# The start of a fused two-layer attention and feed-forward kernel: an opening phase for eight tiles instead of 64, with the rest of x and mask fetched and prepared inside layer 0

## Chip, cores and metric

The kernel runs on one core of one Trainium2 chip. The metric is the device time of one execution in microseconds (us), and the median of several runs is compared. A core has TensorE (PE in the profile, PEld for its weight loads), VectorE (DVE), ScalarE (ACT), GpSimd (POOL), SyncE (SP, which here only issues DMAs) and 16 DMA engines that all queues share.

## What is computed

Two layers on x, 128 sequences of 64 tokens with 128 features. Each layer adds a gated cross-attention (16 heads of 8, keys and values from a context of the same shape) and a gated feed-forward part: a mixture of 64 experts in layer 0, a network quantised to four bits in layer 1.

```python
x = x + tanh(g_xattn[0]) * attn0(layernorm(x), ctx, ctx, mask, w_q, w_k, w_v, w_o)
x = x + tanh(g_ffn[0])   * moe(layernorm(x), gate_w, gate_bias, ...)   # 6 of 64 experts per token
x = x + tanh(g_xattn[1]) * attn1(layernorm(x), ctx, Wq, bq, Wk, bk, Wv, bv)
x = x + tanh(g_ffn[1])   * fp4_ffn(layernorm(x), w_gate, w_up, w_down)

def layernorm(x):                        # no learned scale
    return (x - x.mean()) / sqrt(x.var() + 1e-5)
# attn0: scores = where(mask == 0, -1e9, q @ k.T / sqrt(8)); softmax; @ v; @ w_o
```

What the change touches is the first layernorm's mean and 1/sqrt(var + eps) for every token, and the mask, an int32 per query and key, which becomes a bf16 bias of 0 or -1e30.

## The kernel before

The 8192 tokens lie as T = 64 tiles of 128 tokens (two sequences), one token per partition, and x stays in SBUF as `x_all` for the whole kernel. The program is a row of phases, each a block in which every engine has its own instruction list. Between two blocks stands a barrier of all five engines: no engine starts the next block before the last one has ended its list of this one. [...]

**`setup_phase`** (L946 to L1025) is the first block. SyncE issues all of x as four DMAs of 1 MB (L970) and all of mask as one of 2 MB (L972). ScalarE issues the constants and 16 small arrays, the weights of both attention layers among them (L986), waits for all 16, and computes two tiny results from them (L988, L989). VectorE takes `bn_stats` of each of the 64 tiles as x lands (L1007), makes mean and variance of all 64 in seven small instructions, each of which waits for the one before it (L1011 to L1019), and turns the whole mask into `bias` (L1024). GpSimd raises the variances of the first eight tiles (`EARLY`) to the power -1/2 (L980).

**`attention_phase`** for layer 0 is the second block. GpSimd raises the other 56 variances first (L387). Then every engine runs software-pipelined steps s = 0, 1, 2, ...: in step s, tile s is normalised ahead (`norm_first`, L623, which writes `xn`), tile s-1 is projected to q, k and v (L459 to L463, `k_sb` L865), tile s-2 gets its scores: the bias comes in by a matmul (L408), then q times k (L416), the row maxima on VectorE (`neg_max`, L853), their subtraction on TensorE (L426) and the exponential on ScalarE. Tile s-3 is transposed and multiplied by v, and tile s-4 gets its result added to x and its new statistics. In steps 5, 7, 9, ... GpSimd makes `rstd` of two tiles (L351), which the second layernorm of step 6 and later waits for. From step 10 on come the router's instructions on VectorE, and from step 15 the indirect DMAs on GpSimd. The context of a tile is fetched two steps ahead by two SyncE DMAs (`cx`, L341). The first 20 steps are written out, later ones run in loops.

Each engine works strictly in the order of its list, so an instruction put ahead of another on VectorE delays it unless VectorE would have waited there anyway.

## Time and profile before

| | us |
|---|---|
| median of three runs (1817.0, 1821.45, 1822.61) | 1821.45 |
| the profiled execution, its own time | 1819.3 |
| its span, first to last instruction | 1817.6 |
| the opening block, to the last engine's end in it | 24.3 |
| first `xn` of layer 0 starts | 26.07 |

The span holds the opening block, attention of layer 0 (whose last indirect DMA starts at 581 us), routing tables and experts (last tile fetched at 951 us), attention of layer 1 (last context fetched at 1506 us) and the last feed-forward part. Only the first some 100 us are touched by the change. In the rows further down, a timeline row reads: start, duration, engine, line, operation, output<-inputs with their shapes, count, and in brackets how long the engine had been idle before and what ended that. A "q" behind an engine's name marks an instruction of its sequencer, such as the issue of a DMA.

### The profile page before, as it was taken

Reading aid. Unit: us, or ns where it says so; the run is one execution under the profiler, and the core shown is the slowest. Engines: PE = TensorE matmul, PEld = TensorE weight load, DVE = VectorE, ACT = ScalarE, POOL = GpSimd, SP = SyncE. Lnnn points to the kernel's source line nnn. Section 1 sums busy time; section 2 is a strip of 40 time slices with the busy share of each in tenths; the row PEclk is TensorE's granted clock in tenths of the full one; section 3 lists DMA queues with packets and bytes.
Section 4 is the critical chain, followed back from the end, with each engine's and each line's share of the span. In section 5 each row is a group of like instructions: output and inputs, shape, how many; then the busy total and the mean of one; then the engine's idle time right before and its main releaser. Section 6 shows DMA issues by size and latency. Waiting matters only on the chain. (4 is left out here: it accounts for less than half of the span.)

```text
span 1817.6 us, 45911 instructions
## 1 busy us (share of the span) xinstructions
PE 1394.5 (77%) x11754; PEld 974.5 (54%) x11755; DVE 1401.2 (77%) x4640; ACT 750.1 (41%) x1835; POOL 1148.1 (63%) x1257
## 2 busy tenths in 40 slices
PE   3988888888883918999992578888877786677666
PEld 1655555555552517888881345555544454455445
DVE  5687877877876518888885677787777776999997
ACT  1555455455451204555551244433444344333332
POOL 2017777777776763444445777777777761788885
PEclk9999899899895859999996687777888778888998
DMA  5412222222211945777772222222222220000000
GB/s 175 114 25 66 64 60 64 61 59 65 64 54 41 277 123 158 214 217 218 217 209 78 64 67 65 65 62 65 64 65 64 63 56 7 9 15 17 14 17 21
DMA packets 218821, 155.53 MB, mean 86 GB/s; under 512 B 93955, under 2 KB 201861, under 8 KB 217861
## 3 DMA queue, kind: packets, MB, share of 16 engines
q0 software_dynamic: 31744, 65.08, 12.2%
q1 hardware_dynamic: 116724, 46.18, 9.4%
q10 hardware_dynamic: 70288, 43.52, 8.2%
q8 instruction: 28, 0.46, 0.1%
q14 instruction: 37, 0.30, 0.1%
HBM read 87.55 MB, written 67.11 MB: 85 GB/s over the span
## 5 line engine op out<-in xcount | busy, mean ns | idle before, releaser
L380 POOL DMA_INDIRECT rows<-rows_out,slot x384 | 370.1, 964 | 131.1 <-issue 106.3
L368 POOL DMA_INDIRECT rows_in<-to_send,slot x324 | 315.6, 974 | 105.7 <-issue 104.8
L449 PEld LDWEIGHTS pt_ps<-const_sb,probs 128*128 128x128 f32 x1024 | 118.1, 151 | 229.3 <-issue 223.0
L449 PE MATMUL pt_ps<-const_sb,probs 128*128 128x128 f32 x1024 | 179.6, 302 | 66.2 <-ACT probs_t L582 65.3
L659 DVE SCALAR_TENSOR_TENSOR x_all<-rows,weights,x_all 128x128 f32 (+1 forms) x384 | 133.4, 347 | 121.3 <-DMA rows<-rows_out,slot 118.6
L1252 POOL DMA_DIRECT2D xin<-rows_in x224 | 120.8, 539 | 164.0 <-issue 152.0
L853 DVE TENSOR_REDUCE neg_max<-score_ps 128x8 bf16<-128x512 f32 x256 | 169.5, 685 | 34.0 <-PE score_ps L416 33.0
L612 ACT ACTIVATE probs<-score_ps 128x512 f32<-128x512 f32 x256 | 142.8, 595 | 113.5 <-PE score_ps L426 110.3
L416 PE MATMUL score_ps<-k_sb,q_sb 64*64 64x512 f32 x1024 | 179.0, 778 | 0.0
L490 PE MATMUL b_ps<-v_sb,probs_t 128*64 128x18 f32 x4096 | 171.3, 218 | 6.3 <-ACT probs_t L602 0.2
L490 PEld LDWEIGHTS b_ps<-v_sb,probs_t 128*64 128x64 f32 x4096 | 146.5, 143 | 39.6 <-issue 22.7
L582 ACT ACTIVATE probs_t<-pt_ps 128x512 f32<-128x512 f32 x128 | 76.4, 597 | 175.3 <-PE pt_ps L449 175.2
L1265 PE MATMUL gu_ps<-wgu_sb,xt_sb 128*128 x896 | 131.9, 291 | 3.4 <-ACT xt_sb L1306 1.9
L1355 DVE COPY wd_now<-wd_sb 64x128 f32 x448 | 106.5, 238 | 30.6 <-issue 24.9
L351 POOL TENSOR_TENSOR rstd<-var_eps,minus_half 128x2 f32<-128x2 f32 x64 | 46.7, 730 | 125.4 <-DVE var_eps L641 125.0
L1265 PEld LDWEIGHTS gu_ps<-wgu_sb,xt_sb 128*128 128x128 f32 x896 | 110.6, 194 | 21.2 <-issue 14.9
L426 PE MATMUL score_ps<-neg_max,ident_b 128*128 128x512 bf16 x256 | 92.2, 416 | 34.0 <-DVE neg_max L853 33.8
L1706 PE MATMUL f_y_ps<-w_dn,f_hqt 128*128 128x128 f32 (+1 forms) x384 | 62.4, 323 | 69.2 <-DVE x_all L1806 65.3
L602 ACT ACTIVATE probs_t<-pt_ps 128x512 f32<-128x512 f32 x128 | 76.4, 597 | 50.3 <-PE pt_ps L449 47.2
L1706 PEld LDWEIGHTS f_y_ps<-w_dn,f_hqt 128*128 128x128 f32 (+1 forms) x384 | 55.7, 228 | 76.8 <-issue 41.3
L1273 PE MATMUL xt_ps<-const_sb,xin 128*128 128x128 f32 x448 | 68.6, 277 | 35.2 <-DMA xin<-rows_in 35.2
L868 DVE SCALAR_TENSOR_TENSOR k_sb<-proj_ps,bk_sb,const_sb 128x512 f32<-128x512 f32 x128 | 95.3, 747 | 0.0
(237 smaller groups left out, 3294.4 us busy)
## 6 DMA issues: line engine op xcount, KB each, us to landing
rows_out<-yout ACTq DMA_DIRECT2D x112, 256.0 KB, 2.7
cx<-in_ctx SPq DMA_DIRECT2D x256, 64.0 KB
xin<-rows_in SPq DMA_DIRECT2D x224, 64.0 KB, 2.0
xin<-rows_in POOLq DMA_DIRECT2D x224, 64.0 KB, 2.8
rows<-rows_out,slot POOLq DMA_INDIRECT x384
rows_in<-to_send,slot POOLq DMA_INDIRECT x324, 2.2
x_all<-in_x SPq DMA_DIRECT2D x4, 1024.0 KB, 9.9
rows_in<-zeros ACTq DMA_DIRECT2D x4, 1024.0 KB, 5.7
```

The source lines that it names most:

```text
L368: pool.indirect_dma_start(M["rows_in"][:, :], bass.IndirectOffsetOnAxis(ap=slot[:, s.k % 4, j:j + 1], axis=0), to_send[:, s.k % 4, :], Non ...
L380: pool.indirect_dma_start(rows[:, s.k % 2, j, :], None, M["rows_out"][:, :], bass.IndirectOffsetOnAxis(ap=slot4[:, s.k % 4, j:j + 1], axis ...
L416: mm = pe.matmul(score_ps[64 * c:64 * c + 64, b, r, :], q_sb[half, b ^ 1, 64 * c:64 * c + 64], k_sb[half, b ^ 1, c, :, :], start=(layer == ...
L449: mm = pe.transpose(pt_ps[:, c, :], probs[:, (s.k - 1) % 2, (4 * r + c) * P:(4 * r + c + 1) * P], ident)
L490: mm = pe.matmul(PV[64 * c:64 * c + 64, 18 * g:18 * g + 18], probs_t[:, (s.k) % 2, g, 64 * c:64 * c + 64], v_sb[:, (s.k - 2) % 4, c, g, :, ...
L612: nc.scalar.activation(probs[:, b, 512 * r:512 * r + 512], score_ps[:, b, r, :], ACT.Exp)\
L659: v.scalar_tensor_tensor(out=xt, in0=rows[:, b, n - 1, :], scalar=at_tile(M["weights"], t)[:, n - 1:n], in1=xt, op0=ALU.mult, op1=ALU.add) ...
L853: v.tensor_reduce(neg_max[:, b, HH * r:HH * r + HH], score_ps[:, b, r, :].rearrange("p (h k) -> p h k", k=S), AX_X, ALU.max, negate=True). ...
L1252: pool.dma_start(xin[:, s.k % 4, u, :], M["rows_in"][bass.ds(r, P), :])\
L1265: mm = pe.matmul(gu_ps[:, b, u, :], xt_sb[:, b ^ 1, u, :], wgu[:, bass.ds(e, 1), :].rearrange("p a d -> p (a d)"), start=True, stop=True)
L1355: ins = v.tensor_copy(wd_sb[rows, b, u // 2, :], wd[rows, bass.ds(e, 1), :].rearrange("p a d -> p (a d)"))
L1706: mm = pe.matmul(y_ps[:, P * u:P * u + P], hqt[0:f1 - f0, b ^ 1, u, j, :], w_dn[0:f1 - f0, j, :], start=(j == 0), stop=(j == 2))
```

## The change

The opening block now handles tiles 0 to 7 only. SyncE issues x and mask of these tiles and nine small arrays that nobody needs at once (`later`, with a semaphore of their own). ScalarE issues the constants, layer 0's four weights and three tiny arrays (`first`). VectorE takes statistics, variance and bias of eight tiles. GpSimd, after its power for the eight tiles, waits for `first` and issues the rest in 14 DMAs: seven of x (eight tiles, 512 KB each), seven of mask (256 KB each).

In layer 0's steps VectorE now makes the statistics of the other 56 tiles, four before and four in the middle of each of the steps 0, 1, 2 (tiles 8 to 31) and 4 to 7 (tiles 32 to 63), and the seven instructions of the variance at the start of steps 3 and 8. GpSimd raises 24 variances ahead of its work for step 5 and 32 ahead of that for step 11, and in between, right after the 24, turns 56 tiles of mask into bias in one instruction of 128x3584. The new waits are: VectorE for x in steps 0 and 4 and for the powers in steps 7 and 18, TensorE for the bias in step 10 and for the `later` arrays in step 6. The integer mask and the statistics lie in the room of the expert weights `wgu`, which are loaded after this phase.

```diff
@@ -38,6 +38,8 @@
 U = 4
 EARLY = 8
+X_CHUNKS = [(8, 32), (32, 64)]
+LATER = 9
...
+            def first_powers(j):
+                lo, hi = X_CHUNKS[j]
+                pool.wait_ge(M["var_done"], 2 + j)
+                nc.gpsimd.tensor_tensor(M["rstd0"][:, lo:hi, :], M["var0"][:, lo:hi, :],
+                                        M["minus_half"][:, 0:1].unsqueeze(1).to_broadcast([P, hi - lo, 1]),
+                                        ALU.pow).then_inc(rstd0_ready, 1)
             def body0(s):
+                if s.const and s.s in (4, 10):
+                    first_powers(s.s // 10)
+                if s.const and s.s == 4:
+                    pool.wait_ge(M["mask_in"][1], 16 * (T - EARLY) // EARLY)
+                    bias_of(nc.gpsimd, M, EARLY, T).then_inc(bias_done, 1)
...
-            if layer == 0:
-
-                nc.gpsimd.tensor_tensor(M["rstd0"][:, EARLY:T, :], M["var0"][:, EARLY:T, :],
-                                        M["minus_half"][:, 0:1].unsqueeze(1).to_broadcast([P, T - EARLY, 1]),
-                                        ALU.pow).then_inc(rstd0_ready, 1)
...
+                if layer == 0 and s.const and s.s == EARLY + 2:
+                    pe.wait_ge(bias_done, 1)
...
+                if layer == 0 and s.const and s.s == NORM:
+                    pe.wait_ge(M["later_in"], 16 * LATER)
...
-                    if s.const and s.s == EARLY:
-                        dve.wait_ge(rstd0_ready, 1)
+                    for j, (lo, _) in enumerate(X_CHUNKS):
+                        if s.const and s.s == min(lo, FIRST_LOOP - 1):
+                            dve.wait_ge(rstd0_ready, j + 1)
...
+            def rest_of_setup(s, half):
+                if not s.const:
+                    return
+                for j, (lo, hi) in enumerate(X_CHUNKS):
+                    first = 4 * j
+                    steps = (hi - lo) // EARLY
+                    if first <= s.s < first + steps:
+                        if s.s == first and half == 0:
+                            dve.wait_ge(M["x_in"][j + 1], 16 * steps)
+                        t0 = lo + EARLY * (s.s - first) + EARLY // 2 * half
+                        for t in range(t0, t0 + EARLY // 2):
+                            v.bn_stats(M["stats0"][:, t, :], M["x_all"][:, t, :]).then_inc(M["stats_done"], 1)
+                    if s.s == first + steps and half == 0:
+                        dve.wait_ge(M["stats_done"], hi)
+                        first_variances(v, then, M, lo, hi).then_inc(M["var_done"], 1)
+                if s.s == PICK and half == 0:
+                    dve.wait_ge(M["later_in"], 16 * LATER)
             def body(s):
                 b = s.k % 2
+                if layer == 0:
+                    rest_of_setup(s, 0)
...
+                if layer == 0:
+                    rest_of_setup(s, 1)
...
+def first_variances(v, then, M, lo, hi):
+    stats0, apart = (M[n][:, lo:hi, :] for n in ("stats0", "apart"))
+    even, odd = stats0[:, :, 1:2], stats0[:, :, 4:5]
+    mean0, var0 = M["mean0"][:, lo:hi, :], M["var0"][:, lo:hi, :]
+    then(v.tensor_tensor(mean0, even, odd, ALU.add))
+    then(v.tensor_scalar(mean0, mean0, 0.5, None, ALU.mult))
+    then(v.tensor_tensor(apart, even, odd, ALU.subtract))
+    then(v.scalar_tensor_tensor(out=apart, in0=apart, scalar=0.25, in1=apart, op0=ALU.mult, op1=ALU.mult))
+    then(v.tensor_tensor(var0, stats0[:, :, 2:3], stats0[:, :, 5:6], ALU.add))
+    then(v.scalar_tensor_tensor(out=var0, in0=var0, scalar=1.0 / D, in1=apart, op0=ALU.mult, op1=ALU.add))
+    return v.tensor_scalar(var0, var0, EPS, None, ALU.add)
+def bias_of(v, M, lo, hi):
+    return v.tensor_scalar(M["bias"][:, lo:hi, :], M["mask_int"][:, lo:hi, :], 0.0, MASKED, ALU.is_equal, ALU.mult)
...
-        small = [(g_sb[:, 0:2], A["g_xattn"].partition_broadcast(P)), (g_sb[:, 2:4], A["g_ffn"].partition_broadcast(P)),
-                 (bq_sb[:, :], A["bq"]), (M["bk"][:, :], A["bk"]), (M["bv"][:, :], A["bv"].partition_broadcast(P)),
-                 (M["gate_bias"][:, :], A["gate_bias"].partition_broadcast(P)), (M["gate_w"][:, :], A["gate_w"]),
+        first = [(M["w"][0][n][:, :], A[f"w0{n}"]) for n in "qkvo"]
+        first += [(g_sb[:, 0:2], A["g_xattn"].partition_broadcast(P)),
+                  (g_sb[:, 2:4], A["g_ffn"].partition_broadcast(P)), (bq_sb[:, :], A["bq"])]
+        later = [(M["gate_w"][:, :], A["gate_w"]), (M["gate_bias"][:, :], A["gate_bias"].partition_broadcast(P)),
+                 (M["bk"][:, :], A["bk"]), (M["bv"][:, :], A["bv"].partition_broadcast(P)),
                  (M["sgu"][:, :], A["sgu"]), (M["sd"][:, :], A["sd"])]
-        small += [(M["w"][layer][n][:, :], A[f"w{layer}{n}"]) for layer in range(2) for n in M["w"][layer]]
+        later += [(M["w"][1][n][:, :], A[f"w1{n}"]) for n in M["w"][1]]
...
-            for j in range(4):
-                sp.dma_start(M["x_all"][:, j * Q4:(j + 1) * Q4, :], A["x"][:, j * Q4:(j + 1) * Q4, :])\
-                    .then_inc(x_in[j], 16)
-            sp.dma_start(mask_sb[:, :, :], A["mask"]).then_inc(mask_in, 16)
+            sp.dma_start(M["x_all"][:, 0:EARLY, :], A["x"][:, 0:EARLY, :]).then_inc(M["x_in"][0], 16)
+            sp.dma_start(M["mask_int"][:, 0:EARLY, :], A["mask"][:, 0:EARLY, :]).then_inc(M["mask_in"][0], 16)
+            for dst, src in later:
+                sp.dma_start(dst, src).then_inc(M["later_in"], 16)
         @block.gpsimd
         def _(pool):
             nc.gpsimd.memset(M["zeros"][:, :], 0.0).then_inc(made, 1)
             nc.gpsimd.memset(half[:, :, :], -0.5).then_inc(made, 1)
             pool.wait_ge(made, 2)
-            pool.wait_ge(var_done, 1)
-            nc.gpsimd.tensor_tensor(M["rstd0"][:, 0:EARLY, :], var0[:, 0:EARLY, :], half[:, :, :], ALU.pow).then_inc(rstd_done, 1)
+            pool.wait_ge(M["var_done"], 1)
+            nc.gpsimd.tensor_tensor(M["rstd0"][:, 0:EARLY, :], M["var0"][:, 0:EARLY, :], half[:, :, :], ALU.pow)\
+                .then_inc(rstd_done, 1)
+            pool.wait_ge(first_in, 16 * len(first))
+            for j, (lo, hi) in enumerate(X_CHUNKS, 1):
+                for t in range(lo, hi, EARLY):
+                    pool.dma_start(M["x_all"][:, t:t + EARLY, :], A["x"][:, t:t + EARLY, :]).then_inc(M["x_in"][j], 16)
+            for t in range(EARLY, T, EARLY):
+                pool.dma_start(M["mask_int"][:, t:t + EARLY, :], A["mask"][:, t:t + EARLY, :])\
+                    .then_inc(M["mask_in"][1], 16)
...
+            dve.wait_ge(M["x_in"][0], 16)
+            for t in range(EARLY):
+                v.bn_stats(M["stats0"][:, t, :], M["x_all"][:, t, :]).then_inc(M["stats_done"], 1)
+            dve.wait_ge(M["stats_done"], EARLY)
+            first_variances(v, then, M, 0, EARLY).then_inc(M["var_done"], 1)
             dve.wait_ge(const_in, 16)
...
-            v.tensor_scalar(M["bias"][:, :, :], mask_sb[:, :, :], 0.0, MASKED, ALU.is_equal, ALU.mult)
+            dve.wait_ge(M["mask_in"][0], 16)
+            bias_of(v, M, 0, EARLY)
```

GpSimd's list at the border of the two blocks, with the semaphores that an instruction waits for. L974 and L943 open and close the first block, L344 opens the second; `barrier_...` is the barrier. Before:

```order
L976 MEMSET zeros 128x128
L977 MEMSET half 128x8
L980 ISA
L980 TENSOR_TENSOR rstd<-var,half 128x8 [waits var_done,made]
L943 UNCONDITIONAL_BRANCH
L344 UNCONDITIONAL_BRANCH [waits barrier_Pool_Activation_PE_DVE_SP_gather]
L387 TENSOR_TENSOR rstd<-var,minus_half 128x56
L351 TENSOR_TENSOR rstd<-var_eps,minus_half 128x2 [waits n_xn2_0,ln_chain_0] x5
L368 DMA rows_in<-to_send,slot 524288x128 [waits slotted_0,zeroed,staged_0]
```

After:

```order
L1041 TENSOR_TENSOR rstd<-var,half 128x8 [waits var_done,made]
L1046 DMA x_all<-in_x 128x1024 [waits first_in]
L1046 DMA x_all<-in_x 128x1024 x6
L1048 DMA wgu_sb<-in_mask 128x512 x7
L1008 UNCONDITIONAL_BRANCH
L346 UNCONDITIONAL_BRANCH [waits barrier_Pool_Activation_PE_DVE_SP_gather]
L361 TENSOR_TENSOR rstd<-var,minus_half 128x24 [waits var_done]
L1003 ISA
L1003 TENSOR_SCALAR bias<-wgu_sb 128x3584 [waits mask_in1]
L353 TENSOR_TENSOR rstd<-var_eps,minus_half 128x2 [waits n_xn2_0,ln_chain_0] x3
L361 TENSOR_TENSOR rstd<-var,minus_half 128x32 [waits var_done]
L353 TENSOR_TENSOR rstd<-var_eps,minus_half 128x2 [waits n_xn2_0,ln_chain_0] x2
```

The 14 DMA issues stand ahead of the barrier, and the bias conversion stands between the 24 powers and the `rstd` of step 5.

VectorE's list in steps 0 to 3 of layer 0 (`k_sb` closes a step's middle, `neg_max` first comes in step 2). Before:

```order
L934 MEMSET top_0 128x4x2
L623 TENSOR_SCALAR xn<-x_all,mean,rstd 128x128 x3
L865 TENSOR_TENSOR k_sb<-proj_ps,const_sb 128x1024
L623 TENSOR_SCALAR xn<-x_all,mean,rstd 128x128
L853 TENSOR_REDUCE neg_max<-score_ps 128x8 x2
L865 TENSOR_TENSOR k_sb<-proj_ps,const_sb 128x1024
L623 TENSOR_SCALAR xn<-x_all,mean,rstd 128x128
L853 TENSOR_REDUCE neg_max<-score_ps 128x8 x2
```

After, the first two steps and the middle of step 2:

```order
L862 BN_STATS wgu_sb<-x_all 128x6 [waits x_in1,set_v_0]
L862 BN_STATS wgu_sb<-x_all 128x6 x3
L637 TENSOR_SCALAR xn<-x_all,mean,rstd 128x128 [waits turned_ps_0] x2
L862 BN_STATS wgu_sb<-x_all 128x6 x8
L637 TENSOR_SCALAR xn<-x_all,mean,rstd 128x128 [waits turned_ps_0]
L862 BN_STATS wgu_sb<-x_all 128x6 x4
L911 TENSOR_TENSOR k_sb<-proj_ps,const_sb 128x1024 [waits scored_0,qv_ready_0]
L862 BN_STATS wgu_sb<-x_all 128x6 x4
L637 TENSOR_SCALAR xn<-x_all,mean,rstd 128x128 [waits turned_ps_0]
L897 TENSOR_REDUCE neg_max<-score_ps 128x8 [waits scored_0,shifted_0]
L897 TENSOR_REDUCE neg_max<-score_ps 128x8 [waits scored_0]
L862 BN_STATS wgu_sb<-x_all 128x6 x4
```

Four statistics stand ahead of the very first `xn` and wait for GpSimd's first three DMAs; four more stand between `neg_max` and `k_sb` of step 2.

## Rows read from the trace of the kernel before

**Rows 1.** The page, its first line.

```profile
span 1817.6 us, 45911 instructions
```

**Rows 2.** Windows: stretch, length, busy us (instructions) per engine, TensorE clock, DMA share, GB/s.

```profile
0.00:10.00 10.00, 0.00 (x0) 0.01 (x1) 3.42 (x20) 0.00 (x0) 0.45 (x7) 1.00 0.73 250
10.00:20.00 10.00, 0.00 (x0) 0.00 (x0) 9.82 (x50) 0.62 (x1) 0.00 (x0) 1.00 1.01 410
```

**Rows 3.** Timeline of the opening block and of the start of layer 0.

```profile
0.90 1.92 SPq L970 DMA_DIRECT2D x_all<-in_x  x4
6.19 3.19 DVE L1007 BATCH_NORM_STATS2 stats<-x_all 128x6 f32<-128x128 f32 x16 [4.98 <-DMA x_all<-in_x]
...
19.52 0.27 DVE L1011 TENSOR_TENSOR mean<-stats 128x64 f32<-128x64 f32 x1
...
21.53 2.39 POOL L980 TENSOR_TENSOR rstd<-var,half 128x8 f32<-128x8 f32 x1 [20.39 <-DVE var L1019]
21.57 2.32 DVE L1024 TENSOR_SCALAR bias<-mask_sb 128x4096 bf16<-128x4096 int32 x1
24.00 0.20 ACT L988 ACTIVATE tanh_g<-g_sb 128x4 f32<-128x4 f32 x1 [3.33 <-DMA w1v_sb<-in_w1v]
...
24.58 9.27 POOL L387 TENSOR_TENSOR rstd<-var,minus_half 128x56 f32<-128x56 f32 x1 [0.65 <-POOLq L943]
...
26.07 0.60 DVE L623 TENSOR_SCALAR xn<-x_all,mean,rstd 128x128 f32<-128x128 f32 x2
```

**Rows 4.** One timeline row, and DMA issues to 24.5 us: KB, us to landing.

```profile
1.36 0.45 ACTq L986 DMA_DIRECT2D g_sb<-in_g_xattn  x1
...
g_sb<-in_g_xattn ACTq DMA_DIRECT2D x1, 1.0 KB, 9.3
g_sb<-in_g_ffn ACTq DMA_DIRECT2D x1, 1.0 KB, 11.3
```

**Rows 5.** Timeline of GpSimd's first indirect DMA, and of two direct ones later.

```profile
126.94 0.16 DVE L837 CAST slot<-slot_f 128x6 uint32<-128x6 f32 x1
...
128.17 1.21 POOL L368 DMA_INDIRECT rows_in<-to_send,slot  x1 [10.19 <-issue]
...
129.68 0.96 POOL L368 DMA_INDIRECT rows_in<-to_send,slot  x1 [0.30 <-issue]
...
676.57 1.12 POOL L1252 DMA_DIRECT2D xin<-rows_in  x2 [0.37 <-issue]
```

**Rows 6.** Timeline of the first steps of layer 0.

```profile
27.37 0.79 PE L459 MATMUL proj_ps<-turned,w0q_sb 128*128 128x128 f32 x2 [0.37 <-ACT turned L590]
...
30.32 1.23 DVE L865 TENSOR_TENSOR k_sb<-proj_ps,const_sb 128x1024 f32<-128x1024 f32 x1 [2.93 <-ACT v_sb L577]
...
39.19 0.46 PE L459 MATMUL proj_ps<-turned,w0q_sb 128*128 128x128 f32 x2 [0.83 <-DVE k_sb L865]
...
47.30 0.34 DVE L623 TENSOR_SCALAR xn<-x_all,mean,rstd 128x128 f32<-128x128 f32 x1
...
49.74 1.29 DVE L853 TENSOR_REDUCE neg_max<-score_ps 128x8 bf16<-128x512 f32 x2 [2.11 <-PE score_ps L416]
...
61.16 0.70 POOL L351 TENSOR_TENSOR rstd<-var_eps,minus_half 128x2 f32<-128x2 f32 x1 [27.32 <-DVE var_eps L641]
```

**Rows 7.** Groups of GpSimd instructions by form: busy us, mean ns, idle before.

```profile
L1692 POOL TENSOR_TENSOR f_ht<-f_ht 128x704 f32<-128x704 f32 x32 | 53.5, 1673 | 9.8 <-DVE f_ht L1802 9.8
...
L1694 POOL TENSOR_TENSOR f_hq<-f_ht,f_hk 128x704 f32<-128x704 f32 x32 | 44.3, 1386 | 2.5
...
L1520 POOL TENSOR_TENSOR f_xq<-f_xt,f_xk 128x256 f32<-128x256 f32 x32 | 19.8, 620 | 2.5
```

**Rows 8.** Timeline of the last phase, and line L1798: min/median/max ns.

```profile
1705.23 1.67 POOL L1692 TENSOR_TENSOR f_ht<-f_ht 128x704 f32<-128x704 f32 x1
...
1706.15 0.79 DVE L1798 TENSOR_SCALAR f_var<-f_mv 128x2 f32<-128x2 f32 x1
...
L1798 DVE TENSOR_SCALAR f_var<-f_mv x32: 158/784/791, 1534.4 to 1772.9; 128x2 f32<-128x2 f32 x32
```

More of the change, by code:

```diff
@@ L300, in attention_phase @@
             seen = M["seen"]
-            rstd0_ready = sem("rstd0_ready")
+            rstd0_ready, aggr_done, bias_done = (sem(n) for n in ("rstd0_ready", "aggr_rest", "bias_done"))
             n_xn2 = ev("n_xn2", NORM)
@@ L984, in _ @@
             act.dma_start(M["const"][:, :], A["const"]).then_inc(const_in, 16)
-            for dst, src in small:
-                act.dma_start(dst, src).then_inc(small_in, 16)
-            act.wait_ge(small_in, 16 * len(small))
+            for dst, src in first:
+                act.dma_start(dst, src).then_inc(first_in, 16)
+            act.wait_ge(first_in, 16 * len(first))
             nc.scalar.activation(M["tanh_g"][:, :], g_sb[:, :], ACT.Tanh)
@@ L1022, in _ @@
             v.tensor_copy(M["tri_b"][:, :], M["const"][:, C_TRI:C_TRI + P])
-            dve.wait_ge(mask_in, 16)
-            v.tensor_scalar(M["bias"][:, :, :], mask_sb[:, :, :], 0.0, MASKED, ALU.is_equal, ALU.mult)
+            dve.wait_ge(M["mask_in"][0], 16)
+            bias_of(v, M, 0, EARLY)
             dve.wait_ge(rstd_done, 1)
@@ L1850, in build @@
         M["sgu"], M["sd"] = sb("sgu_sb", [P, 4 * I]), sb("sd_sb", [P, D])
-        setup_phase(nc, M, A)
+        for n, k in (("x_in", 1 + len(X_CHUNKS)), ("mask_in", 2)):
+            M[n] = [ctx.enter_context(nc.semaphore(f"{n}{j}")) for j in range(k)]
+        for n in ("later_in", "stats_done", "var_done"):
+            M[n] = ctx.enter_context(nc.semaphore(n))
         with ExitStack() as experts:
             M["wgu"] = experts.enter_context(nc.sbuf_tensor("wgu_sb", [P, E, 2 * I], F32))
+            room = M["wgu"][:, :, :].rearrange("p e i -> p (e i)")
+            M["mask_int"] = room[:, 0:T * S].bitcast(I32).rearrange("p (t s) -> p t s", s=S)
+            M["stats0"] = room[:, T * S:T * (S + 6)].rearrange("p (t n) -> p t n", n=6)
+            M["apart"] = room[:, T * (S + 6):T * (S + 7)].rearrange("p (t n) -> p t n", n=1)
+            setup_phase(nc, M, A)
             M["wgu_in"] = experts.enter_context(nc.semaphore("wgu_in"))
```

32 lines of the change are left out of this document (8 added, 24 removed).

## The prediction, written before the change was timed

> **What bounds the kernel now.** I read the page's span first [rows 1], then the windows of the first 20 us, then the timeline of the opening block and of layer 0's first steps. The page says nothing about the place that the change touches: the opening takes 1.4% of the span. In the windows [rows 2] TensorE does nothing for 20 us, and the DMA share is 0.73 and then 1.01 with 410 GB/s. The opening moves 7 MB through a full set of DMA engines, so it ends when bytes and small transfers have landed. The timeline [rows 3] shows which wait ends last: VectorE is through with `bias` at 21.57+2.32 = 23.89 us, GpSimd with its eight powers at 23.92, and ScalarE, waiting for the last small weight, starts `tanh_g` at 24.00. All three would have to come earlier. The barrier opens some 0.3 us after ScalarE's end, at 24.6, and 1.5 us later VectorE writes the first `xn` at 26.07. Everything after that is one dependent row of steps to the end of the kernel, so what is won or lost at the start stays.
>
> **What the opening becomes.** *Landing of eight tiles:* the first 1 MB of x released VectorE at 6.19 us. Half of it at the 410 GB/s of [rows 2] is 1.3 us less: 4.9 us. *Statistics:* 16 took 3.19 us [rows 3], so eight take 1.6: 6.5 us. *Variance:* from the first of its instructions at 19.52 to GpSimd's start at 21.53 it is 2.0 us with 64 tiles; with eight I take 1.8: 8.3 us. *Powers:* 56 took 9.27 us [rows 3] and 2 took 0.70 [rows 6], so each is 0.158 us on a base of 0.4, and eight are 1.7: 10.0 us. (The 2.39 us of the eight before ended with VectorE's `bias`, 0.03 us after it; that one shrinks to an eighth. 10.7 us is the other bound.) *Weights:* ScalarE now issues 8 DMAs instead of 17, half a microsecond apart [rows 4], to 5 us. Their landing took long because each descriptor stood beside a large one of x or mask; with only 0.75 MB of those in flight I expect the last at 7 to 8.5 us, before GpSimd asks.
>
> *The 14 issues:* these are the new tail, since GpSimd's issues stand ahead of the barrier. A direct DMA of 128 rows costs GpSimd half of 1.12 us [rows 5], so 14 cost 7.9 us. The first indirect one started 1.07 us after its last input (127.10 to 128.17) and took 0.25 us longer than the next one's 0.96 [rows 5]; I add 1.0 us for a first use. GpSimd ends at 10.0+7.9+1.0 = 18.9, and the barrier opens at 19.2 instead of 24.6: **5.4 us gained**. The rows measured are of 512 bytes, the new ones of 4 KB and 2 KB. If the cost follows the number of rows it is 0.56 us each, if longer rows take two descriptors it is 1.1 us. I take 0.56, because the number of rows is the same, and keep the other for the range: 7.6 us more.
>
> **What comes back inside layer 0.** 56 statistics at 0.20 us are 11.2 us and two variance chains 1.7 us each, on an engine that is idle much of the time in steps 0 to 8. What counts is where it is not.
> - Step 0: four statistics ahead of the first `xn`, nothing beside them: +0.8 us. x for them was issued first and is in by 16 us.
> - Step 1: twelve more (2.4 us) and an `xn` lie in VectorE's 2.93 us wait ahead of `k_sb` [rows 6]: 0.
> - Step 2: four ahead of `k_sb`. TensorE waited 0.83 us for just this `k_sb` at 39.19 [rows 6]: +0.8 us in full.
> - Steps 3 to 8: the halves ahead of `neg_max` have 2.11 us of idle time in step 4 [rows 6], and less from step to step; the halves ahead of `k_sb` delay it, but TensorE asks for it a good microsecond later. I take +0.2 in all, and 2 us as the upper bound.
> - The context of tiles 0 and 1: issued when the barrier opens, while 3.7 MB of x and 1.8 MB of mask, at 410 GB/s from about 12 us, run until about 25. Two DMAs of tiny arrays landed 2.4 us apart beside x [rows 4], so a descriptor of 8 KB held up the other queue by about 0.3 us (8 per engine and DMA), and one of 2 KB by about 0.08. Tile 0's two DMAs have 32 per engine: 2.4 us beside the mask. They were ready before TensorE asked at 27.37 [rows 6], and it asks 0.8 us later now: I take +0.7, between 0 and 3.
>
> **GpSimd's bias conversion** has no like in the trace, and it is the largest unknown. GpSimd's streaming instructions took 620 ns for 256 elements and 1386 for 704 [rows 7], 1.71 ns for each further one: 3584 make 6.3 us. The slowest row [rows 7], 1673 ns for 704, gives 8.5. These have two inputs and the new one has a single input, so less is possible. It starts once the 24 powers are done: `k_sb` of step 2 ends (it released TensorE at 39.19 [rows 6], so at about 39.0), the variance chain takes 1.7 us, the powers 4.2 us. On the clock of the kernel before, with 1.6 us of delay from steps 0 and 2, that is 40.6+1.7+0.3+4.2 = 46.8 us, so it would end at 53.1. GpSimd's own next work, the `rstd` of step 5, comes at 61.16 after an idle time of 27.32 us [rows 6]: hidden, up to a conversion of 16 us.
>
> But VectorE is held. In the last phase VectorE's `f_var`, a two-element instruction, takes 158 ns at its shortest and 784 in the median, and it ends at 1706.94, just when GpSimd's L1692 ends at 1706.90 [rows 8]. Long powers did not do this: the two first `xn` took 0.60 us in the middle of the 9.27 us power [rows 3]. So a streaming instruction on GpSimd stops a `tensor_scalar` on VectorE until its end, and `xn` is a `tensor_scalar` of the same kind. The one at 47.30 [rows 6] falls into the conversion, and `neg_max` of step 4 (49.74, now 51.34) stands behind it. It would start at 53.4: **+2.1 us**. Generally it is the conversion's length less 4.2 us: 0 for a short one, 4.3 us at 8.5.
>
> [...]
>
> [...]
>
> **Sum:** -5.4 +0.8 +0.8 +0.2 +0.7 +2.1 = **-0.8 us**. The profiled execution's 1819.3 us would become 1818.5; it lies 2.2 us under the median, so against the median of 1821.45 I predict **1820.7 us**. About 0.3% (5.5 us) is what a measurement of this kernel can tell from no change.
>
> **Rivals.**
> 1. *The conversion is short (under 4.2 us) or holds nobody.* For it: single input. Against it: [rows 7] and [rows 8]. -2.9 us, 1818.6: still no measurable difference.
> 2. *GpSimd's issues become the bound of the opening.* Decides from 0.95 us per DMA, where the opening alone gains nothing (10.0+13.3+1.0+0.3 = 24.6). At 1.1 us each it opens at 26.8, and with 4.6 us coming back it is +6.8: 1828.3, slower. For it: rows eight times as long. Against it: [rows 5], same number of rows.
> 3. *The conversion is very long*, as the powers are at 158 ns each. From 16 us on it delays `rstd` of step 5 as well. At 5 ns per element (18 us) `neg_max` is held 13.8 us, not 2.1: +10.9, 1832.4. Against it: all three forms of [rows 7] are below 2.4 ns.
> 4. *Everything hides:* issues without first-use cost, contexts in time, no hold, statistics under idle time: -5.4-1.0+0.8 = -5.6 us: 1815.9, faster by a hair. For it: VectorE's idle time; against it: step 2's 0.83 us wait and the first `xn`.
> 5. *It doesn't shorten the opening at all*, because `first` or x of eight tiles land hardly earlier. Speaks against it: only 1.7 MB instead of 7 lie ahead of the border. With 3.9 to 4.6 us coming back, 1825.4 to 1826.0.
>
> **How the numbers follow.** My forecast 0.45, rival 1 0.20, rival 2 0.12, rival 3 0.07, rival 4 0.11, rival 5 0.05. Forecast, rivals 1 and 5 lie within 0.3% (0.70, of which I give 0.02 to slower for upper bounds adding up, and 0.02 to faster): faster 0.13, same 0.66, slower 0.21. The range reaches to rival 4 and to rival 2 below, leaving out rival 3 and the far sides of the others: 1815.0 to 1829.0.
>
> **What would show it.** The first `xn` near 21.5 us, not 26.1 (step 0's statistics ahead of it); GpSimd's last issue at 18.9 us and the barrier right behind it, with ScalarE and VectorE long done; each issue at 0.56 us; TensorE's wait for `k_sb` in step 2 at 1.6 us, not 0.8; GpSimd's conversion 6.3 us long, and one `xn` several microseconds long that ends with it; `neg_max` of step 4 held behind it; from step 9 on every interval as before. I am wrong if an issue takes a microsecond, if the conversion is outside 4 to 9 us, or if no `xn` is stretched.

## The result, and the profile after

The changed kernel took **1839.74 us** in the median (4 runs, 1837.24 to 1841.83), the kernel before 1821.59 (4 runs beside them, 1817.0 to 1822.61). The ratio is 1.0104, with a 95% interval of 1.0086 to 1.0122: 18 us slower, where 1820.7 and a range of 1815 to 1829 had been forecast. The profiled execution took 1839.75 us, 20.5 more than the one of before.

The page of the changed kernel begins so; [rows 1] is its like.

```profile
span 1838.1 us, 45943 instructions
```

Its timeline of the opening block and of the start of layer 0, against [rows 3]; the columns are those of [rows 3], and a line with "x7" is seven instructions in one row.

```profile
5.07 1.64 DVE L1075 BATCH_NORM_STATS2 wgu_sb<-x_all 128x6 f32<-128x128 f32 x8 [3.86 <-DMA x_all<-in_x]
...
8.30 1.96 POOL L1041 TENSOR_TENSOR rstd<-var,half 128x8 f32<-128x8 f32 x1 [7.17 <-DVE var L998]
...
10.63 0.20 ACT L1057 ACTIVATE tanh_g<-g_sb 128x4 f32<-128x4 f32 x1 [4.62 <-DMA bq_sb<-in_bq]
...
10.92 3.97 POOL L1046 DMA_DIRECT2D x_all<-in_x  x7 [0.66 <-DMA bq_sb<-in_bq]
14.83 3.78 POOL L1048 DMA_DIRECT2D wgu_sb<-in_mask  x7
28.71 1.27 DVE L972 COPY v_sb<-const_sb 128x8 f32<-128x8 f32 x16 [19.96 <-PEq L1008]
...
30.85 0.59 DVE L637 TENSOR_SCALAR xn<-x_all,mean,rstd 128x128 f32<-128x128 f32 x2
```

Down to 18.6 us this is nearly the forecast, row by row: x lands at 5.07 us, statistics, variance and eight powers end at 10.3, GpSimd issues from 10.9 to 18.6. Then nothing shows for ten microseconds, and the next block begins at 28.7, not at 19.2. What stands in the gap is no busy instruction. It is in the view of line L1008, the end of the opening block; columns are line, queue, operation, count, ns min/median/max, start of the first and the last in us.

```profile
L1008 PEldq DRAIN  x1: 8/8/8, 1.0 to 1.0; - x1
L1008 SPq DRAIN  x1: 125/125/125, 6.1 to 6.1; - x1
...
L1008 DVEq DRAIN  x1: 10/10/10, 10.5 to 10.5; - x1
L1008 ACTq DRAIN  x1: 312/312/312, 10.6 to 10.6; - x1
...
L1008 POOLq DRAIN  x1: 11628/11628/11628, 16.8 to 16.8; - x1
L1008 SPq EVENT_SEMAPHORE  x1: 17/17/17, 28.6 to 28.6; - x1
...
L1008 PEldq EVENT_SEMAPHORE  x1: 51/51/51, 28.6 to 28.6; - x1
```

All five engines have a DRAIN here and then meet. GpSimd's starts at 16.8, while its last issues still run, takes 11.63 us and ends at 28.4; at 28.6 the other four are let through, TensorE too, whose DRAIN was at 1.0 us. In the kernel before it is the same picture with another engine last: TensorE's DRAIN is at 1.0 us, ScalarE's is the last to end, at 24.3, the others pass at 24.5, and the next block's first instruction starts at 24.58 [rows 3]. The windows of that stretch (columns as in [rows 2]) show what it outlasts:

```profile
20.00:22.00 2.00, 0.00 (x0) 0.00 (x0) 0.00 (x0) 0.00 (x0) 0.00 (x0) 1.00 1.04 418
...
24.00:26.00 2.00, 0.00 (x0) 0.00 (x0) 0.00 (x0) 0.00 (x0) 0.00 (x0) 1.00 1.02 399
26.00:27.00 1.00, 0.00 (x0) 0.00 (x0) 0.00 (x0) 0.00 (x0) 0.00 (x0) 1.00 0.65 242
27.00:28.00 1.00, 0.00 (x0) 0.00 (x0) 0.00 (x0) 0.00 (x0) 0.00 (x0) 1.00 0.01 4
```

The transfers that GpSimd issued run at some 400 GB/s until shortly before 27 us. The last of them, issued at 18.0, counts as landed 9.8 us later, at 27.8, and 0.6 us after that the DRAIN ends. No engine works in those windows.

The second place is where step 4 stands, against [rows 6], in the changed kernel's timeline:

```profile
44.72 0.51 PE L471 MATMUL proj_ps<-turned,w0q_sb 128*128 128x128 f32 x2 [1.60 <-DVE k_sb L911]
...
46.11 4.21 POOL L361 TENSOR_TENSOR rstd<-var,minus_half 128x24 f32<-128x24 f32 x1 [27.50 <-DVE var L998]
...
50.42 12.31 POOL L1003 TENSOR_SCALAR bias<-wgu_sb 128x3584 bf16<-128x3584 int32 x1
...
53.65 9.17 DVE L637 TENSOR_SCALAR xn<-x_all,mean,rstd 128x128 f32<-128x128 f32 x1
...
61.43 1.38 DVE L897 TENSOR_REDUCE neg_max<-score_ps 128x8 bf16<-128x512 f32 x2
```

The conversion is 12.31 us long, twice the forecast. `xn`, a third of a microsecond elsewhere, is held 9.17 us and ends at 62.82, 0.09 us after the conversion's end at 62.73. (The profile starts `neg_max` at 61.43, inside the held `xn`, and ends it with `xn`, at 62.81.) TensorE's wait for `k_sb` in step 2 is 1.60 us, as forecast.

### The profile page after: what moved, and what is told of

It is laid out like the page before. It is cut to its first block and busy times, and to the rows that moved or that the text cites. A ratio compares the mean times of both kernels' runs of the same rounds, so it can differ in the third digit from the quotient of the medians.

```text
span 1838.1 us, 45943 instructions
## 1 busy us (share of the span) xinstructions
PE 1408.4 (77%) x11754; PEld 985.0 (54%) x11755; DVE 1410.9 (77%) x4654; ACT 749.8 (41%) x1835; POOL 1169.9 (64%) x1273
## 5 line engine op out<-in xcount | busy, mean ns | idle before, releaser
L1413 DVE COPY wd_now<-wd_sb 64x128 f32 x448 | 107.4, 240 | 28.6 <-issue 21.4
L1764 PE MATMUL f_y_ps<-w_dn,f_hqt 128*128 128x128 f32 (+1 forms) x384 | 67.7, 342 | 66.4 <-DVE x_all L1864 58.3
L1764 PEld LDWEIGHTS f_y_ps<-w_dn,f_hqt 128*128 128x128 f32 (+1 forms) x384 | 60.6, 245 | 74.1 <-issue 47.6
```

Source lines behind the costliest of these rows:

```text
L1413: ins = v.tensor_copy(wd_sb[rows, b, u // 2, :], wd[rows, bass.ds(e, 1), :].rearrange("p a d -> p (a d)"))
L1764: mm = pe.matmul(y_ps[:, P * u:P * u + P], hqt[0:f1 - f0, b ^ 1, u, j, :], w_dn[0:f1 - f0, j, :], start=(j == 0), stop=(j == 2))
```

## The experiments

Lateness here is the start of an instruction less the start of the same one in the kernel before, from the profiled executions. The first `xn` tells what the opening did; `k_sb` number 5 (at 57.4 us in the kernel before) is the second behind the conversion, number 9 (83.7 us) lies behind everything that the change adds to VectorE (GpSimd's 32 powers and the wait for the bias come after it; at number 13 the changed kernel is as late, +13.3), and number 64 is the last of layer 0. "Median" is the median less that of the kernel before beside it (1822.46 to 1822.66; changed kernel 1821.59, `mask_after_border` 1821.81), all in us.

| run | first xn | k_sb 5 | k_sb 9 | k_sb 64 | median |
|---|---|---|---|---|---|
| changed kernel | +4.8 | +14.0 | +13.2 | +17.8 | +18.2 |
| mask_after_border | -0.6 | +8.2 | +7.5 | +11.3 | +13.0 |
| issue_after_border | -6.0 | +3.2 | +2.4 | +7.2 | +6.5 |
| issue_by_sync | -5.7 | +10.6 | +9.8 | +14.8 | +17.1 |
| bias_in_pieces | +5.6 | +4.8 | +4.6 | +10.0 | +11.1 |
| one_small_gpsimd_dma | +1.5 | +1.1 | +1.1 | +3.6 | +3.8 |
| border_and_bias_mended | -5.9 | -4.0 | -4.8 | -2.3 | -4.6 |
| border_mended_bias_in_pieces | -5.8 | -3.8 | -4.6 | -1.4 | -0.7 |
| statistics_two_steps_later | -13.2 | -12.3 | -11.5 | -10.3 | -8.5 |
| delayed_by_four | +4.3 | +3.8 | +3.8 | +6.0 | +3.0 |
| delayed_before | +8.7 | +7.9 | +7.9 | +9.9 | +8.1 |
| delayed_by_thirteen | +13.2 | +13.2 | +13.2 | +16.2 | +14.4 |

### The border: does GpSimd's DRAIN wait for its own transfers?

**Issued behind the border.** The 14 DMAs of GpSimd are taken from the opening block and put first in its next one.

```diff
+            if layer == 0:
+                for j, (lo, hi) in enumerate(X_CHUNKS, 1):
+                    for t in range(lo, hi, EARLY):
+                        pool.dma_start(x_all[:, t:t + EARLY, :], M["x_in_dram"][:, t:t + EARLY, :])...
+                for t in range(EARLY, T, EARLY):
+                    pool.dma_start(M["mask_int"][:, t:t + EARLY, :], M["mask_in_dram"][:, t:t + EARLY, :])...
             run_steps(pool, (FIRST_LOOP, T), LAST, body0 if layer == 0 else body1)
...
-            pool.wait_ge(first_in, 16 * len(first))
-            for j, (lo, hi) in enumerate(X_CHUNKS, 1):
...
```

> The changed kernel, but GpSimd issues its 14 DMAs of x and mask as the first thing of the second block instead of the last thing of the first. Theory A (GpSimd may not cross the border of the blocks before its own DMAs have landed: its DRAIN took 11.6 us, to 28.4, when the DMA traffic ended at about 27): no long DRAIN, border at about 11.2 us instead of 28.6; VectorE then waits for x of tiles 8 to 31 until about 17, first xn at about 18 instead of 30.9, total 12 to 13 us below the changed kernel, so about 1827. Rival A' (the border is late because of something else in the opening, weights or statistics): first xn after 25, total within 3 us of the changed kernel. If it comes to less than 10 us gain with a first xn at 18, the rest is contexts that queue beside x and mask.

1828.94 us (10 runs), ratio 1.0037 (1.0023 to 1.005). From its view of the block's end, and from its timeline:

```profile
L1016 POOLq DRAIN  x1: 2059/2059/2059, 8.5 to 8.5; - x1
```

```profile
11.32 1.29 DVE L980 COPY v_sb<-const_sb 128x8 f32<-128x8 f32 x16 [2.39 <-PEq L1016]
11.85 3.98 POOL L403 DMA_DIRECT2D x_all<-in_x  x7 [1.41 <-POOLq L1016]
...
19.24 0.87 DVE L870 BATCH_NORM_STATS2 wgu_sb<-x_all 128x6 f32<-128x128 f32 x4 [6.62 <-DMA x_all<-in_x]
20.03 0.59 DVE L645 TENSOR_SCALAR xn<-x_all,mean,rstd 128x128 f32<-128x128 f32 x2
```

GpSimd's DRAIN falls to 2.06 us, the length of its powers, and the border opens at 11.3. Here the next wait comes out: VectorE waits 6.62 us for x of tiles 8 to 31, whose statistics stand ahead of the first `xn`. So of the 17 us that the border gives back, 10.8 arrive. (The expectation had x there at 17 us and the first `xn` at 18; it came at 20.0, and the median missed 1827 by 2 us.)

**Issued by SyncE.** The same loops ahead of the border, with `sp` for `pool`, after SyncE's own wait for `first`.

```diff
+            sp.wait_ge(first_in, 16 * len(first))
+            for j, (lo, hi) in enumerate(X_CHUNKS, 1):
+                for t in range(lo, hi, EARLY):
+                    sp.dma_start(M["x_all"][:, t:t + EARLY, :], A["x"][:, t:t + EARLY, :])...
...
```

> The changed kernel, but the same 14 DMAs at the same point (after the first weights, ahead of the border) come from SyncE, not from GpSimd. Theory A (the wait for landing belongs to GpSimd's DRAIN, SyncE's DRAIN took 0.1 us with 2 MB of mask still in flight in the kernel before): border at 10.7 + 14 x 0.45 = 17.0 to 17.5 us, first xn at about 19.5, total about 11 us below the changed kernel, 1829. Rival (any engine's border waits for the DMAs issued in the block): border at 28 as in the changed kernel, total 1840.

1839.52 us (4 runs), ratio 1.0079 (1.0052 to 1.0107). From the view of the block's end, the windows and the timeline:

```profile
L1008 SPq DRAIN  x1: 122/122/122, 17.9 to 17.9; - x1
```

```profile
18.00:20.00 2.00, 0.00 (x0) 0.00 (x0) 1.70 (x21) 0.00 (x0) 0.00 (x0) 1.00 1.04 424
...
24.00:26.00 2.00, 0.00 (x0) 0.00 (x0) 0.00 (x0) 0.00 (x0) 0.00 (x0) 1.00 1.05 384
```

```profile
18.24 1.27 DVE L972 COPY v_sb<-const_sb 128x8 f32<-128x8 f32 x16 [9.25 <-PEq L1008]
...
20.38 0.59 DVE L637 TENSOR_SCALAR xn<-x_all,mean,rstd 128x128 f32<-128x128 f32 x2
...
28.51 0.76 PE L471 MATMUL proj_ps<-turned,w0q_sb 128*128 128x128 f32 x2 [7.21 <-DMA cx<-in_ctx]
```

SyncE's DRAIN takes 0.12 us with the DMAs full behind it, and the border opens at 18.2: it is GpSimd's DRAIN that waits for transfers, not SyncE's. The time was missed all the same, by 10 us. I had left out that SyncE also fetches the contexts: they now stand behind 5.5 MB in its own queue, and TensorE waits for `cx` until 28.5. The wait moved, it didn't go.

**Half of them ahead.** GpSimd issues its seven DMAs of x ahead of the border and the seven of the mask first thing behind it.

```diff
+            if layer == 0:
+                for t in range(EARLY, T, EARLY):
+                    pool.dma_start(M["mask_int"][:, t:t + EARLY, :], M["mask_in_dram"][:, t:t + EARLY, :])...
             run_steps(pool, (FIRST_LOOP, T), LAST, body0 if layer == 0 else body1)
...
-            for t in range(EARLY, T, EARLY):
-                pool.dma_start(M["mask_int"][:, t:t + EARLY, :], A["mask"][:, t:t + EARLY, :])...
```

> The kernel after, with GpSimd issuing its seven DMAs of x ahead of the border as before and its seven of the mask as the first thing in the next block; what is computed is the same. In the kernel after, GpSimd's DRAIN took 11.63 us and ended at 28.5 us, 1.2 us after the DMA traffic had fallen to zero at 27.3. Theory A, the DRAIN ends when the DMAs that GpSimd issued have landed: the seven of x are 3.67 MB, at the 410 GB/s of that stretch 9 us; they are issued from 10.9 to 14.9 and begin to land at about 12.4, so the traffic ends near 21.5, the DRAIN near 22.7 (7.8 us long) and the border opens near 22.9, 5.8 us earlier than 28.7. The mask's issues follow it and are hidden, since it is used at 46 us. Median 1839.7 - 5.8 = 1834. Theory B, GpSimd's DRAIN after direct DMAs costs a fixed 11 to 12 us whatever is in flight: it would end at 14.9 + 11.6 = 26.5 and the border would open at 26.7, median 1837.7. Theory C, the DRAIN grows with the number of DMAs issued and not with what is in flight (11.63 us for 14, so 5.8 for 7): the border at 20.9, median 1832.

1834.78 us (6 runs), ratio 1.0065 (1.0048 to 1.0083). Block's end, windows and timeline:

```profile
L1012 POOLq DRAIN  x1: 9194/9194/9194, 13.9 to 13.9; - x1
```

```profile
21.00:22.00 1.00, 0.00 (x0) 0.00 (x0) 0.00 (x0) 0.00 (x0) 0.00 (x0) 1.00 0.96 385
22.00:23.00 1.00, 0.00 (x0) 0.00 (x0) 0.00 (x0) 0.00 (x0) 0.00 (x0) 1.00 0.08 29
```

```profile
23.38 1.27 DVE L976 COPY v_sb<-const_sb 128x8 f32<-128x8 f32 x16 [14.16 <-PEq L1012]
```

The traffic ends at 22.1 us, the last DMA of x (issued at 14.5) counts as landed 8.2 us later, at 22.7, the DRAIN ends at 23.1 and the border opens at 23.4 (22.9 expected by theory A, 26.7 and 20.9 by the others). With the bytes in flight the end of the DRAIN moved, as theory A says: a third of the bytes less, 5.3 us earlier.

**One small one in the kernel before.** GpSimd fetches `w1v` at its start instead of ScalarE, and waits for it, so that nothing is in flight at the border.

```diff
+            pool.dma_start(M["w"][1]["v"][:, :], A["w1v"]).then_inc(by_pool, 16)
             nc.gpsimd.memset(M["zeros"][:, :], 0.0).then_inc(made, 1)
...
+            pool.wait_ge(by_pool, 16)
...
```

> The kernel before, with one of the 64 KB weights fetched by GpSimd at the start of the opening instead of by ScalarE at its end, and waited for by GpSimd before its powers. Theory A (the DRAIN waits for landing, nothing more): the transfer has long landed, DRAIN ends with the powers at 24, total equal to the kernel before within 1 us, or 0.5 us faster for the one transfer less on ScalarE. Rival A'' (a DRAIN after any GpSimd DMA costs a fixed 8 to 12 us, as 8.0 and 10.0 us stand between two blocks later in the same trace): border 8 to 12 us later, total about 1831.

1826.3 us (10 runs), ratio 1.0014 (1.0 to 1.0027). Block's end and timeline:

```profile
L943 POOLq DRAIN  x1: 4012/4012/4012, 21.7 to 21.7; - x1
```

```profile
21.77 3.81 POOL L982 TENSOR_TENSOR rstd<-var,half 128x8 f32<-128x8 f32 x1 [19.29 <-DVE var L1021]
```

There is no fixed price of 8 to 12 us. It isn't free either: the eight powers took 3.81 us, not the 2.39 of [rows 3], and the first `xn` came 1.5 us later. The median is 3.8 us above the kernel before (the interval on the ratio reaches from 0 to 4.9 us), where theory A had put it within 1 us. That the powers grew was not expected, and I have no cause for it, nor for the rest.

### The hold: does the conversion's single instruction cost the rest?

**In fourteen pieces.** GpSimd's conversion is cut into instructions of four tiles; TensorE waits for all of them.

```diff
-                    bias_of(nc.gpsimd, M, EARLY, T).then_inc(bias_done, 1)
+                    for lo in range(EARLY, T, 4):
+                        bias_of(nc.gpsimd, M, lo, lo + 4).then_inc(bias_done, 1)
...
```

> The changed kernel, but GpSimd converts the mask in 14 instructions of four tiles instead of one of 56. Theory B (one GpSimd instruction holds a tensor_scalar of VectorE until its own end: xn took 9.17 us and ended 0.09 us after the conversion): each piece takes about 0.95 us, xn of step 4 takes at most 1.3 us instead of 9.17, neg_max of step 4 starts near 54.6 instead of 61.4, total 6 to 7 us below the changed kernel, 1833. Rival B' (the two engines share a port by bandwidth, so VectorE is slow as long as GpSimd streams, however cut): xn as long as before, total unchanged.

1833.56 us (5 runs), ratio 1.0057 (1.0035 to 1.0079). Its timeline, where the changed kernel had the 12.31 and the 9.17 us:

```profile
50.47 5.70 POOL L1004 TENSOR_SCALAR bias<-wgu_sb 128x256 bf16<-128x256 int32 x5
...
51.65 1.07 POOL L1004 TENSOR_SCALAR bias<-wgu_sb 128x256 bf16<-128x256 int32 x1
...
52.09 0.33 DVE L638 TENSOR_SCALAR xn<-x_all,mean,rstd 128x128 f32<-128x128 f32 x1
53.75 1.29 DVE L898 TENSOR_REDUCE neg_max<-score_ps 128x8 bf16<-128x512 f32 x2 [1.33 <-PE score_ps L429]
```

(The 51.65 row is the second of the five pieces of the row above, shown by itself.) The pieces take 1.07 us each with 0.08 us between them, 16 us in all, longer than the one instruction. But `xn` is back at 0.33 us. In the table `k_sb` 5 is 9.2 us less late than in the changed kernel, with a first `xn` 0.8 us later. So the hold came from the one long instruction, and not from GpSimd's streaming as such.

What happens at a piece is another matter. It would be natural to think that `xn` gets in between two pieces, but the trace does not show that: it runs from 52.09 to 52.42 us, inside the piece from 51.65 to 52.72, at its usual length. In `border_mended_bias_in_pieces` another `xn` of 0.40 us lies inside a piece as well. A piece of 256 elements held it not even to its own end, and no run shows why. (GpSimd's spans in the profile are rough.)

The opening of this run is that of the changed kernel, and it adds a case for the border: its last DMA, issued at 17.9, took 10.7 us to land, 28.6 instead of 27.8, and the DRAIN ended at 29.2 instead of 28.4.

```profile
L1009 POOLq DRAIN  x1: 12527/12527/12527, 16.7 to 16.7; - x1
```

### Both mended, and a version that beats both kernels

**Border and bias mended.** As `issue_after_border`, and in place of GpSimd's conversion VectorE converts eight tiles in each of steps 3 to 9.

```diff
+                if 3 <= s.s < 10 and half == 1:
+                    if s.s == 3:
+                        dve.wait_ge(M["mask_in"][1], 16 * (T - EARLY) // EARLY)
+                    lo = EARLY * (s.s - 2)
+                    bias_of(v, M, lo, lo + EARLY).then_inc(bias_done, 1)
```

> The changed kernel with both suspected costs taken away: GpSimd's 14 DMAs behind the border, and the mask's rest converted by VectorE, eight tiles (0.42 us) in the middle of each of the steps 3 to 9. If theories A (DRAIN) and B (hold) are the whole cause, the first xn stands at 20 us (VectorE still waits for x of tiles 8 to 31 until 19), no xn is stretched, the first router step is reached some 5 us earlier than in the kernel before, and the total is 1829 - 8 = 1821, or 1819 if the conversion hides fully on VectorE. Rival (the statistics spread over VectorE's steps cost more than the 1.6 us seen in steps 0 and 2): 1825 or more.

1817.87 us (12 runs), ratio 0.9974 (0.996 to 0.9988). A conversion in its timeline:

```profile
39.54 0.42 DVE L1013 TENSOR_SCALAR bias<-wgu_sb 128x512 bf16<-128x512 int32 x1
```

**The statistics two steps later.** In addition the statistics start in step 2, when x has landed, and the second powers move from step 10 to 12.

```diff
-                if s.const and s.s in (4, 10):
+                if s.const and s.s in (4, 12):
...
-                    first = 4 * j
+                    first = 4 * j + 2
```

> As border_and_bias_mended, with the statistics of tiles 8 to 63 in steps 2 to 4 and 6 to 9 and the variances at the start of steps 5 and 10, so that nothing stands ahead of the first xn. Expected: border at 11, first xn at 12.8 instead of 20, k_sb of step 2 waits for x until 19; the first steps gain some 6 us on border_and_bias_mended, of which 3 to 5 stay: 1816 to 1818. Rival (contexts queue beside x and mask, so TensorE waits for them instead): the first q_sb stands more than 3 us behind the first xn plus 2.5, and the total is as border_and_bias_mended.

**1813.99 us** (10 runs), ratio 0.9954 (0.9939 to 0.997), 8.5 us faster than the kernel before, 26 faster than the changed one and 2 below the range expected. Its timeline:

```profile
12.85 0.60 DVE L642 TENSOR_SCALAR xn<-x_all,mean,rstd 128x128 f32<-128x128 f32 x2
...
16.26 0.28 ACT L587 ACTIVATE q_sb<-proj_ps 128x128 f32<-128x128 f32 x1 [2.16 <-PE proj_ps L480]
...
19.49 0.87 DVE L867 BATCH_NORM_STATS2 wgu_sb<-x_all 128x6 f32<-128x128 f32 x4 [1.17 <-DMA x_all<-in_x]
```

The first `xn` comes 13.2 us before that of [rows 3], with the contexts in time (ScalarE's wait ahead of `q_sb` is 2.16 us; in `issue_by_sync`, where they were late, it was 8.97), and the statistics of step 2 wait 1.17 us for x.

**Border mended, bias in pieces.** `issue_after_border` and `bias_in_pieces` together; of the diffs above this one stands on top of the first.

```diff
-                    bias_of(nc.gpsimd, M, EARLY, T).then_inc(bias_done, 1)
+                    for lo in range(EARLY, T, 4):
+                        bias_of(nc.gpsimd, M, lo, lo + 4).then_inc(bias_done, 1)
```

> The changed kernel with GpSimd's 14 DMAs behind the border and its conversion cut into 14 instructions. The two gains seen one by one, 10.6 and 6.0 us of the medians, should add if A and B are independent: 1839.5 - 10.6 - 7 = 1822, equal to the kernel before. Rival (they overlap, since an earlier border moves the conversion to a place where VectorE would wait anyway): 1826 or more.

1821.82 us (12 runs), ratio 0.9996 (0.9983 to 1.001). By themselves the two edits gave back 10.8 and 6.2 us: 1839.7-17.0 = 1822.7. The two causes add, and together they take back the whole loss, to within the interval. What is not there in the median is the gain that the change was made for: this run is 4.6 us early at `k_sb` 9 and 0.7 at the end.

### What a mere delay does

The lateness of the changed kernel at `k_sb` 9 is 13.2 us, its median 18.2 above. To see whether a late start by itself grows, `bias` is filled some times more on VectorE in the opening of the kernel before, each filling waiting for the one before it.

```diff
+            for _ in range(4):
+                then(v.memset(M["bias"][:, :, :], 0.0))
             dve.wait_ge(mask_in, 16)
```

> A control: the kernel before with four memsets of bias, one after the other, on VectorE in the opening, 4 to 8 us, and nothing else. If what is lost at the start is lost once (what the prediction took for granted), the total rises by just the delay of the first xn. Rival (the later loop depends on when it starts, through the granted clock of TensorE: the changed kernel was 13.3 us late at step 12 and 17.8 at the end of layer 0): the total rises by 3 to 5 us more than the first xn, and the distance between step 12 and step 63 is longer than before.

1830.57 us (11 runs), ratio 1.005 (1.0035 to 1.0066). The same with two and with six fillings:

```diff
-            for _ in range(4):
+            for _ in range(2):
```

> The kernel before with two chained fillings of bias (1.76 us each and 0.5 us between them) instead of four ahead of its conversion on VectorE: each cost 2.26 us in the run with four, whose first xn came 8.7 us later, so here it comes 8.7 - 4.5 = 4.2 us later. What is computed is the same. What is open: the changed kernel was 13.2 us late at step 8 and 18.2 us in the median, and five of its variants also gained 3 to 6 us between step 8 and the end, the control of 8.7 us none. Theory A, it is a matter of where TensorE's stretches at the lower granted clock fall among the steps, which a mere delay also moves: then the delays of 4 and 13 us come out up to 5 us away from their own length, one of them by 2 us at least. Theory B, a mere delay is always lost once and nothing comes later, and the changed kernel's late part has a cause in its own code: this one is 1822.5 + 3.6 (4.2 less the 0.6 that the control lost again by step 8) = 1826.1, within 1.5.

```diff
-            for _ in range(4):
+            for _ in range(6):
```

> The same with six fillings: the first xn 8.7 + 4.5 = 13.2 us later than in the kernel before, near the lateness that the changed kernel has at step 8. Theory A (where the stretches at the lower granted clock fall decides the late part): up to 5 us beyond 12.5, near the changed kernel's own +18.2, 1835 to 1840. Theory B (a mere delay is lost once): 1822.5 + 12.6 = 1835.1, within 1.5.

1825.62 us (12 runs), ratio 1.002 (1.0004 to 1.0037), and 1837.05 (6 runs), ratio 1.007 (1.0047 to 1.0093). Medians of +3.0, +8.1 and +14.4 us stand against 3.8, 7.9 and 13.2 at `k_sb` 9: a delay is lost about once, within 1.2 us. That favours theory B without settling it. None is off by the 2 us that theory A asked of one of them, but the largest, 1837.05, lies within the 1835 to 1840 that theory A gave for that run, and 0.5 us above theory B's edge, and its interval (8.6 to 17.0 us) covers both. All three profiles show 2 to 3 us more at `k_sb` 64 than at `k_sb` 9, where their medians show about none. That may lie in the profiled execution of before, which all are compared with: its 1819.3 us are 3 us under the medians of the kernel before.

## Why the prediction was wrong, point by point

**The step that failed is "GpSimd ends at 18.9, and the barrier opens at 19.2".** The first half held: the 14 issues took 7.7 us (7.9 forecast), 0.55 each, and ended at 18.6. The second half took an issue for the end of GpSimd's part. The missing term is the DRAIN, which holds GpSimd, and with it every engine, until the DMAs that GpSimd issued have landed: 28.7 instead of 19.2, **+9.5 us**. Shown by taking the DMAs out from before it (DRAIN 2.06 us), by giving them to another queue (0.12 us), and by halving their number (border 5.3 us earlier, again just behind the last landing). The forecast took for granted that the landing of a DMA has no part in the border, and opened it 0.3 us behind the last issue. For the DMAs of SyncE these runs bear that out (in `issue_by_sync` its DRAIN ended at 18.0 us and the border opened at 18.2, with 424 GB/s moving between 18 and 20 us), for those of GpSimd they refute it.

The trace of before could have told. These are its views of the opening block's end and of four later blocks' ends:

```profile
L943 SPq DRAIN  x1: 122/122/122, 3.4 to 3.4; - x1
L943 POOLq DRAIN  x1: 2486/2486/2486, 21.5 to 21.5; - x1
...
L211 POOLq DRAIN  x2: 3006/4387/5768, 583.1 to 1498.1; - x2
...
L1030 POOLq DRAIN  x1: 4947/4947/4947, 668.6 to 668.6; - x1
...
L1178 POOLq DRAIN  x1: 2877/2877/2877, 951.4 to 951.4; - x1
```

At L943 GpSimd has issued no DMA, and its DRAIN covers its own powers. L1178 is the nearest like of the change: GpSimd ends a block with direct DMAs, issues the last until 951.8 us, their transfers end at 953.6, and the DRAIN ends at 954.3. L1030 ends the block in which GpSimd issues 60 indirect DMAs, the last at 666.1 us; its DRAIN runs to 673.5, and the next DMA starts at 675.02. Landing alone does not explain that one, as the DMA engines have moved nothing since 668 us:

```profile
668.00:669.00 1.00, 0.00 (x0) 0.00 (x0) 0.00 (x0) 0.00 (x0) 0.00 (x0) 0.50 0.00 0
```

The two of L211, also behind indirect DMAs, likewise outlast their traffic, the first by 3.6 us (582.5 to 586.1). What the DRAIN waits for there stays open; in the opening, where the DMAs are direct, it ended 0.3 to 0.6 us behind the last landing each time. I had only looked at busy instructions, and these are not counted as busy. SyncE's row would have misled: 0.12 us at 3.4 us, with the x of the opening on its way.

At the changed kernel's opening block's end TensorE's and VectorE's DRAINs took 8 and 10 ns, SyncE's and ScalarE's 0.1 and 0.3 us, and GpSimd's 11.63 us.

**The second term was right in its mechanism and wrong in size:** "GpSimd's bias conversion … 6.3 us" and "+2.1 us". It measured 12.31 us, 3.4 ns per element, outside the bounds of 4 to 9 that I had given and well past the slowest row of [rows 7]. `xn` was held to its end as forecast. (The general form, that a streaming instruction stops a `tensor_scalar` until its end, went too far: pieces of 256 elements did not.) The held time is 9.17 us, and lateness rises from +5.8 at `k_sb` 3 to +14.0 at `k_sb` 5, where with pieces it rises from 4.2 to 4.8: some 7.6 us for the hold instead of 2.1. Rival 3 (an unusually long conversion) was nearest to this; the time it gave rested on 5 ns per element and an opening that gained 5.4 us.

**What held:** x in at 5.07 us (4.9), powers done at 10.3 (10.0), GpSimd's last issue at 18.6 (18.9), step 0's statistics (+0.7 between border and first `xn`, 0.8 forecast), the wait for `k_sb` in step 2 (1.60 us), powers that hold nobody, GpSimd's own next work hidden (its wait ahead of `rstd` of step 5 is still 11.65 us). Two small terms within this cancelled, by luck: the last array of `first` (`bq_sb`) landed at 10.6 (6.4 us after its issue; in the kernel before it was 13.7), not by 8.5, so that GpSimd waited 0.66 us for it, and the 1.0 us for a first use did not show. **The contexts' +0.7** did not come: the traffic beside which they should have landed late was over when the border opened. In `issue_after_border` the border opened at 11.3, and they had 9 us to land before the first `xn` (the first two took 1.9 and 2.0 us). That a large transfer's rows hold up another queue by so much each was my estimate from [rows 4]; these runs did not test it.

**The sum again:** -0.8, +9.5 for the border, +5.5 for the hold, -0.7 for the contexts is +13.5; measured +13.2 at `k_sb` 9.

**What stays open:** the way from there to +18.2. A mere delay of that size gives +14.4, so some 4 us more may come in the rest of the kernel; but the intervals of the two (15.7 to 22.2 us and 8.6 to 17.0 us) overlap, so that even this is not certain. The variants on which GpSimd converts the bias show 3.9 to 7.3 us of the same kind between `k_sb` 9 and the median, the one with DMAs behind the border and the conversion on VectorE 0.2, but the fastest one 3.0, also without that conversion, and `one_small_gpsimd_dma`, which has nothing of the change, 2.7. TensorE's granted clock does not settle it. The profiled executions differ in it (0.847 against 0.855 over the span), but the four executions of the changed kernel reach from 0.847 to 0.856, and those of the kernel before beside `delayed_before` from 0.842 to 0.858. In layer 0 the changed kernel takes longer where its clock is lower (`k_sb` 50 to 51: 7.93 us at 0.57 of full speed against 7.03 at 0.76), but also where the clock is full in both (51 to 52: 9.54 against 9.01). No cause was found.
